# Spectral mixing with the weights as the moving operand, its results passed to synthesis through DRAM

### What does this kernel compute?

```python
xf = jnp.fft.rfft(x, axis=-1) * (2.0 * jnp.pi / nlon)
x_spec = jnp.einsum('lmt,bctm->bclm', pct * w, xf)                                  # analysis
wc = weights[..., 0] + 1j * weights[..., 1]                                         # (128, 128, 32, 32) complex
out_block = jnp.einsum('bilm,iolm->bolm', x_spec[:, :, :32, :32], wc[:, :, :32, :32])  # mixing
xf_out = jnp.einsum('lmt,bclm->bctm', pct, out_spec)                                # synthesis, l and m below 32
out = jnp.fft.irfft(xf_out, n=nlon, axis=-1) * nlon
x = x + out
```

### What does the change do?

In mixing the weights become the moving operand (128 output channels wide) and the 16 values of a degree and order the stationary one, copied by VectorE in two forms: `straight`, and `crossed` with real and imaginary parts exchanged and one of them negated. Both products of a mode are summed in PSUM, on 16 partitions at one of four offsets. VectorE copies each half of a degree to `mix_out`, and ScalarE's queue stores it to DRAM, ordered by sample. The two weight buffers are reloaded each after its own mixes. In synthesis the gather, the turns and the copies to `by_l` are gone; `by_l` has two buffers, which GpSimd's queue loads from DRAM, two samples ahead of the loop.

```diff
+    mixed_spec = nc.dram_tensor("mixed_scratch", (2, B, MODES, MODES, P), F32).ap()
...
-            spec = sb("spec", [P, L, MODES, 2, B])
+            spec_scope = ExitStack()
+            spec = spec_scope.enter_context(nc.sbuf_tensor("spec", [P, L, MODES, 2, B], F32))
 
...
                 sb, ps, sem = alloc(scope)
                 LL = 2
+                SB = 2 * B
                 wl = [sb(f"wl{i}", [P, P, LL, RI_M]) for i in range(2)]
-
-                obank = [[ps(f"obank{l}_{c}", [P, MODES, 2, B]) for c in range(2)] for l in range(LL)]
+                straight = [sb(f"straight{i}", [P, MODES, 2, B]) for i in range(2)]
+                crossed = [sb(f"crossed{i}", [P, MODES, 2, B]) for i in range(2)]
+                mix_out = sb("mix_out", [P, 4, P])
+
+                obank = [[ps(f"obank{l}_{c}", [P, 4, P]) for c in range(2)] for l in range(LL)]
                 w_loaded = [sem(f"w_loaded{i}") for i in range(2)]
-                mixed, mixed_out = sem("mixed"), sem("mixed_out")
+                out_stored = sem("out_stored")
+                mixed, mixed_out, turned_in = sem("mixed"), sem("mixed_out"), sem("turned_in")
                 block = scope.enter_context(nc.Block(name="mixing"))
                 w_rows = weights.rearrange("i o l m c -> i o l (m c)")
+                mixed_rows = mixed_spec.rearrange("s b l m o -> (s b) l m o")
                 LOADS = L // LL
-                OUT_STEPS = 3
+                QUADS = 4
 
                 @block.sync
                 def _(sp):
-                    with sp.Fori(0, LOADS // 2) as t:
+                    for i in range(2):
+                        sp.dma_start(wl[i][:], w_rows[:, :, i * LL:(i + 1) * LL, :]).then_inc(w_loaded[i], 16)
+                    with sp.Fori(0, LOADS // 2 - 1) as t:
                         for i in range(2):
-                            sp.wait_ge(mixed, t * (2 * LL))
-                            sp.dma_start(wl[i][:], w_rows[:, :, bass.ds((t * 2 + i) * LL, LL), :]).then_inc(w_loaded[i], 16)
+                            sp.wait_ge(mixed, (t * 2 + i + 1) * (LL * 2))
+                            sp.dma_start(wl[i][:], w_rows[:, :, bass.ds((t * 2 + 2 + i) * LL, LL), :]).then_inc(w_loaded[i], 16)
 
                 @block.tensor
                 def _(pe):
@@ -1168,35 +1177,62 @@
                         for i in range(2):
                             pe.wait_ge(w_loaded[i], t * 16 + 16)
                             for l in range(LL):
-                                pe.wait_ge(mixed_out, (t * 2 + i) * (OUT_STEPS * LL))
-                                for m in range(MODES):
-                                    part = spec[:, bass.ds((t * 2 + i) * LL + l, 1), m, :, :].rearrange("p a s b -> p (a s b)")
-                                    for c in range(2):
-                                        mm = nc.tensor.matmul(obank[l][c][:, m].rearrange("p s b -> p (s b)"),
-                                                              wl[i][:, :, l, 2 * m + c], part, start=True, stop=True)
-                                mm.then_inc(mixed, 1)
+                                n = (t * 2 + i) * LL + l
+                                pe.wait_ge(turned_in, n * 3 + 3)
+                                for c in range(2):
+                                    pe.wait_ge(mixed_out, n * 2 + c + 1)
+                                    for r in range(QUADS):
+                                        for q in range(4):
+                                            m = 16 * c + 4 * r + q
+                                            to = obank[l][c][32 * r:32 * r + SB, q, :]
+                                            nc.tensor.matmul(to, straight[l][:, m].rearrange("p s b -> p (s b)"), wl[i][:, :, l, 2 * m],
+                                                             start=(q == 0), stop=False, skip_group_check=True)
+                                            mm = nc.tensor.matmul(to, crossed[l][:, m].rearrange("p s b -> p (s b)"), wl[i][:, :, l, 2 * m + 1],
+                                                                  start=False, stop=True, skip_group_check=True)
+                                    mm.then_inc(mixed, 1)
 
                 @block.vector
                 def _(dve):
-                    with dve.Fori(0, LOADS // 2) as t:
-                        for i in range(2):
-                            for l in range(LL):
-                                n = (t * 2 + i) * LL + l
-                                out = spec[:, bass.ds(n, 1), :, :, :].rearrange("p a m s b -> p (a m) s b")
-                                dve.wait_ge(mixed, n + 1)
-                                nc.vector.tensor_copy(out.rearrange("p m s b -> p m (s b)"),
-                                                      obank[l][0][:].rearrange("p m s b -> p m (s b)")).then_inc(mixed_out, 1)
-                                dve.wait_ge(mixed_out, n * OUT_STEPS + 1)
-                                nc.vector.tensor_tensor(out[:, :, 0], out[:, :, 0], obank[l][1][:, :, 1], ALU.subtract).then_inc(mixed_out, 1)
-                                nc.vector.tensor_tensor(out[:, :, 1], out[:, :, 1], obank[l][1][:, :, 0], ALU.add).then_inc(mixed_out, 1)
-
+                    def take(part, l):
+                        nc.vector.tensor_scalar(straight[l][:].rearrange("p m s b -> p m (s b)"), part.rearrange("p m s b -> p m (s b)"),
+                                                1.0, None, ALU.mult).then_inc(turned_in, 1)
+                        nc.vector.tensor_scalar(crossed[l][:, :, 0, :], part[:, :, 1, :], -1.0, None, ALU.mult).then_inc(turned_in, 1)
+                        nc.vector.tensor_scalar(crossed[l][:, :, 1, :], part[:, :, 0, :], 1.0, None, ALU.mult).then_inc(turned_in, 1)
+
+                    for l in range(LL):
+                        take(spec[:, l], l)
+                    for l in range(LL):
+                        for c in range(2):
+                            nc.vector.memset(obank[l][c][:], 0.0).then_inc(mixed_out, 1)
+                    with dve.Fori(0, L // LL) as t:
+                        for l in range(LL):
+                            n = t * LL + l
+                            for c in range(2):
+                                dve.wait_ge(mixed, n * 2 + c + 1)
+                                dve.wait_ge(out_stored, (n * 2 + c) * (16 * QUADS))
+                                nc.vector.tensor_copy(mix_out[:], obank[l][c][:]).then_inc(mixed_out, 1)
+                            nxt = (n + LL) & (L - 1)
+                            take(spec[:, bass.ds(nxt, 1), :, :, :].rearrange("p a m s b -> p (a m) s b"), l)
+
+                @block.scalar
+                def _(act):
+                    with act.Fori(0, L) as n:
+                        for c in range(2):
+                            act.wait_ge(mixed_out, n * 2 + c + 5)
+                            for r in range(QUADS):
+                                first = 16 * c + 4 * r
+                                act.dma_start(mixed_rows[:, bass.ds(n, 1), first:first + 4, :].rearrange("p a m o -> p (a m) o"),
+                                              mix_out[32 * r:32 * r + SB]).then_inc(out_stored, 16)
+                    act.wait_ge(out_stored, 2 * 16 * QUADS * L)
+
+
+            spec_scope.close()
...
-                picked = sb("picked", [P, 2, MODES, L])
-                by_l = sb("by_l", [L, MODES, 2, P])
+                by_l = [sb(f"by_l{i}", [L, MODES, 2, P]) for i in range(2)]
...
-                NT = 2 * MODES // 4
                 NZ = MODES // 2
+                SETS = min(2, B)
+                by_l_loaded = [sem(f"by_l_loaded{i}") for i in range(2)]
...
+                by_l_rows = mixed_spec.rearrange("s b l m o -> b l m s o")
+
                 @block.gpsimd
                 def _(pool):
-                    with pool.Fori(0, NG // NR) as t:
-                        for i in range(NR):
-                            pool.wait_ge(S["y_added"], t * (2 * NR) + 2 * i + 2)
-                            pool.dma_start(y_rows[:, bass.ds((t * NR + i) * RG, RG), :], out[i][:]).then_inc(stored[i], 16)
+                    for s in range(SETS):
+                        for c in range(2):
+                            pool.dma_start(by_l[s][:, :, c, :], by_l_rows[s, :, :, c, :]).then_inc(by_l_loaded[s], 16)
+                    with pool.Fori(0, B // SETS) as bb:
+                        for s in range(SETS):
+                            b = bb * SETS + s
+                            with pool.Fori(0, GPS // NR) as j:
+                                t = b * (GPS // NR) + j
+                                for i in range(NR):
+                                    pool.wait_ge(S["y_added"], t * (2 * NR) + 2 * i + 2)
+                                    pool.dma_start(y_rows[:, bass.ds((t * NR + i) * RG, RG), :], out[i][:]).then_inc(stored[i], 16)
+                            pool.wait_ge(S["z_done"], b * NZ + NZ)
+                            for c in range(2):
```

(74 more changed lines are left out.)

### Where does the old version spend its time?

One profiled execution on the slowest core, in us unless ns is written; L12 is line 12 of the kernel. 1 busy time (PEld: TensorE's weight loads), 2 busy tenths in 40 slices (PEclk: granted clock), 3 DMA queues, 4 the chain that ended last, 5 costly groups with the idle time before them and its releaser, 6 DMA issues. The chain is left out here.

```text
span 19008.0 us, 370546 instructions
## 1 busy us (share of the span) xinstructions
PE 17786.7 (94%) x124807; PEld 15303.5 (81%) x125834; DVE 15228.4 (80%) x20080; ACT 7711.3 (41%) x14158; POOL 6747.1 (35%) x3601
## 2 busy tenths in 40 slices
PE   6799999999999999999999999999999988877788
PEld 5688888888888888888888888888888878877766
DVE  7899999999999999999999999999999931100033
ACT  0344444444444444444444444444444432200033
POOL 0344444444444444444444444444444410000011
PEclk9899999999999999999999999999999965555589
DMA  8000000000000001000000000000000023344367
GB/s 291 29 31 31 33 33 31 32 34 31 31 32 34 31 31 35 31 31 32 34 31 31 32 34 31 32 34 31 31 32 34 31 82 96 97 117 112 114 249 275
DMA packets 894534, 1149.54 MB, mean 60 GB/s; under 512 B 38000, under 2 KB 762992, under 8 KB 894192
## 3 DMA queue, kind: packets, MB, share of 16 engines
q1 hardware_dynamic: 857648, 1015.01, 16.4%
q0 software_dynamic: 36864, 134.23, 1.7%
HBM read 880.66 MB, written 268.44 MB: 60 GB/s over the span
## 5 line engine op out<-in xcount | busy, mean ns | idle before, releaser
L493 POOL TENSOR_TENSOR prod_old<-prod_old,co_src 128x512 f32<-128x512 f32 x1537 | 2173.0, 1414 | 3598.3 <-DVE minus_dab L582 2303.6
L886 PE MATMUL cbank<-conv_w,convin 128*128 128x128 f32 x24720 | 3093.7, 275 | 53.9
L886 PEld LDWEIGHTS cbank<-conv_w,convin 128*128 128x128 f32 x24720 | 3003.4, 192 | 38.7 <-issue 0.7
L924 PE MATMUL sum_bank<-mats,prod_c 128*128 128x128 f32 x20504 | 2686.6, 274 | 119.2 <-DVE prod_c L579 119.2
L924 PE MATMUL sum_bank<-mats,prod_w 128*128 128x128 f32 x20504 | 2686.3, 274 | 17.2
L579 DVE TENSOR_TENSOR prod_c<-co_cross,h_bank 128x1020 f32<-128x1020 f32 (+1 forms) x4100 | 2625.8, 681 | 0.0
L804 ACT COPY h_turned<-sum_bank 128x512 f32<-128x512 f32 x2051 | 1200.8, 585 | 3351.4 <-PE sum_bank L924 3351.4
L924 PEld LDWEIGHTS sum_bank<-mats,prod_c 128*128 128x128 f32 x20504 | 2296.6, 141 | 240.3 <-DVE prod_c L579 240.1
L579 DVE TENSOR_TENSOR prod_w<-co_cross,h_bank 128x1024 f32<-128x1024 f32 x2050 | 2483.3, 1211 | 0.0
L924 PEld LDWEIGHTS sum_bank<-mats,prod_w 128*128 128x128 f32 x20504 | 2295.4, 141 | 137.9 <-DVE prod_w L579 137.9
L493 POOL TENSOR_TENSOR s<-x,norm_scale 128x1536 f32<-128x1536 f32 x258 | 889.9, 3449 | 2442.1 <-ACT f L737 1883.9
(11 more groups left out here) (153 smaller groups left out, 30794.7 us busy)
## 6 DMA issues: line engine op xcount, KB each, us to landing
x<-in_x SPq DMA_DIRECT2D x515, 512.0 KB, 4.2
stat_rows<-in_x SPq DMA_DIRECT2D x256, 512.0 KB, 4.9
x_scratch<-x_tile SPq DMA_DIRECT2D x256, 512.0 KB, 2.6
an_rows<-x_scratch SPq DMA_DIRECT2D x256, 512.0 KB, 3.8
wl<-in_L_conv_weights SPq DMA_DIRECT2D x16, 8192.0 KB, 55.7
sy_rows<-x_scratch SPq DMA_DIRECT2D x256, 512.0 KB, 6.1
y<-sy_out POOLq DMA_DIRECT2D x256, 512.0 KB, 6.8
x<-in_x SPq DMA_DIRECT2D x518, 128.0 KB, 3.7
```

The costliest lines, as they stand in the source:

```text
L493: nc.gpsimd.tensor_tensor(out, a, b, op).then_inc(done, 1)
L886: mm = nc.tensor.matmul(cbank[:, :, :, g4 * CB:(g4 + 1) * CB], convin[:, g, dx:dx + P], conv_w[:, g, dx], start=False, stop=(g4 == NB_ // ...
L924: mm = nc.tensor.matmul(bank[:, h, r], tile[:, r, h * HALF:(h + 1) * HALF], mat(through), is_transpose=True, start=(start and h == 0 and r ...
```

### How fast was the old version?

| what | value |
|---|---|
| median of three runs | 19002.92 us (19001.92 to 19003.64) |
| profiled execution, its own time | 19009.84 us |
| its span | 19008.0 us |
| TensorE busy over the span | 17786.7 us (94%) |
| VectorE busy over the span | 15228.4 us (80%) |
| mixing: matmuls, busy time | 4096, 890.9 us |
| mixing: TensorE idle until a weight load landed | 311.2 us |
| weight load (8 MB), issue to landing | 36.6 to 78.4 us, median 55.7 us |
| store of four output rows (512 KB), issue to landing | 6.8 us |

### What happened to the run time?

Run time went down by 3.0%.

The changed kernel takes 18422.48 us (median of four runs, 18421.6 to 18431.99) against 19003.28 us before: a ratio of 0.9695, 95% interval 0.9678 to 0.9712, so 581 us less. The profiled execution has a span of 18419.9 us.

The account below looks back on a forecast made before the run. The prediction took mixing to be bound by alternating weight loads and mixes, not by one engine. Sum: 19003 - 567 (mixing) - 86 (synthesis) = 18350 us, 18643 at half clock; likeliest 18365, range 18310 to 18660 us.

Parts of the forecast that it names:

- Loads overlap with mixing: Mixing: reloading each buffer once used up removes the common wait; sixteen loads of 37 us take 600 us.
- The clock decides: Mixing: clock rises from 0.50 with 65% chance, cutting matmuls per load from 55.7 to about 35 us; 567 us saved.
- Its other branch, half the clock: Mixing: clock stays at 0.50, matmuls keep 55.7 us per load; stage 943 us, 274 saved, kernel 18643 us.
- Mixing bound by its loads: Mixing at the risen clock: 600 + 35 + 15 for stores is 650 us, 567 saved.
- Synthesis: Synthesis: each sample loses 10.7 us before its first Legendre matmul, 86 us in eight samples; replacing loads charged nothing.
- Stores in series: Mixing: 64 stores from one buffer each queue 37 us behind a weight load; mixing 2400 us, kernel 20100; slower 0.04.

### Why the prediction held, and where its account failed

The kernel became faster by 581 us, 3.05%, because mixing went from 1217 to 705 us and synthesis from 1052 to 978 us. The main causes are two gains in mixing of about equal size: weight loads that no longer stop TensorE (252 us), and matmuls that run at the same time where their results go to different partition offsets of PSUM (some 225 us). The time lies 57 us above the 18365 us forecast and inside the range of 18310 to 18660 us. For mixing that was partly luck: one of its two steps was wrong, and an effect that the forecast didn't have stood in for it.

**Loads overlap with mixing: right.** Before, the reloads of both weight buffers waited for the same mixes; the forecast was that loads and mixes overlap once each buffer is reloaded after its own. With that alone done to the kernel before, it took 18749 us, 252 us less; with that alone undone in the changed kernel, 18692 us, 270 us more. TensorE's idle time for weights went from 311.2 to 41.5 us, the first load.

**"The clock decides": wrong, and this is the step that failed.** The forecast said that the clock would rise from 0.50 to 1.00, that a matmul instruction would then take 130 ns, the mixing of one load 35 us, and that the loads of 37 us would bind the stage. The clock did rise, to 0.99, but not for the reason given, that mixing now uses 128 rows of TensorE: the old operands used 128 rows too, and with only the reloading changed they stayed at 0.50 over 917 us. What raised it, no run separates. And the rise brought nothing: matmul instructions of one partition offset start every 217 ns, at 0.50 and at 1.00 alike. The 130 ns came from transposes whose moving operand is contiguous; here its elements lie 512 bytes apart. With the moving operand read contiguously (which multiplies other weights than the reference, at the same count), the instructions start every 109 ns at 1.00, mixing shrinks by another 82 us, and the kernel takes 18339 us. So the strided read took all that the clock gave. The Trainium skill, "SBUF — State Buffer", section "Specifications (TRN2)", says that SBUF reads at full bandwidth only when accesses hit a 16-byte line at least twice; a step of 512 bytes never does. The trace agrees with the direction: 217 against 109 ns at 1.00. At 0.50 hardly any such cost shows: 34 strided instructions in 5.6 us, 38 contiguous ones in 6.0 us (at 0.52), 165 and 158 ns each. That the 16-byte lines are the reason, and not another cost of the step, no run separates.

**What stood in for the clock: work on two partition offsets at once.** By 217 ns each, the 4096 instructions take 889 us, no less than the 891 us before. They took 664, because the results go to four partition offsets, which is possible now that a result has 16 partitions instead of 128: at each change of offset the last mode of one and the first of the next run together, 16 instructions in the time of 12. With all results on one offset, where they overwrite each other but nothing else differs, the kernel took 18647 us, 224 us more, and TensorE 217 ns for each. The Trainium skill, "TensorEngine Tiling (Array Packing)", section "Key Properties", says that different tiles, parts of the array that are each tied to partitions of their own, can execute weight loads and matmuls in parallel; the trace agrees, with four instructions in 0.61 us where one offset has two. The forecast did not think of this, and without it the time would have been at the slow end of its range. Its other branch, half the clock, put 943 us for mixing; with the overlap the stage would have run as it did at either clock, as far as the few microseconds at 0.50 show.

**Mixing bound by its loads: wrong.** 650 us was forecast and 705 came, 55 us more: a load's mixing takes 41.5 us and a load lands in 38.0, and TensorE has no pause to speak of after the first load (664 us busy in 665.5). This is most of the miss.

**Synthesis: right, somewhat too large.** 86 us was forecast, 74 came. The distance between samples fell by 12 us, more than the 10.7 us forecast, but a gain was forecast for all eight samples, and nothing was charged for the loads from DRAM. The first sample waits for its load and starts its Legendre matmuls 18 us into the stage, as late as before; and the kernel ends with a reload that no sample reads, so that its last output store is issued 10.8 us before the end instead of 4.0 us. No run changed synthesis alone.

**Stores in series: no harm here.** The forecast's way to a slower kernel was that the 64 halves of the mixed result are stored in series from one buffer, each behind 37 us of weight loading. They landed in 4.7 us (median; 1.6 to 14.6), and VectorE's 373 us of waiting were hidden by TensorE. They are not far off: once the contiguous read made TensorE faster, VectorE waited 506 us for the stores and TensorE 138 us for VectorE.

The account of the 581 us: by the runs, 252 us from reloading each buffer after its own use and some 225 us from the overlap of partition offsets; by the profile alone, 27 us of waiting for VectorE between loads, which the old order keeps when only the reloading is changed and the new one doesn't have, and 74 us in synthesis. They add to 578.

### What carries over to other kernels?

A matmul instruction's price can't be taken over from rows with another access pattern: at the full clock the moving operand's stride alone made 217 ns out of 109. Before a forecast is built on the clock, look for a stretch that runs the same instruction at both clocks; where the count is the same, the clock is not what binds. And a stationary operand of few columns, 16 here, is worth more when neighbouring instructions write to different 32-partition offsets than when they stay on one.

### What did the runs show of the hardware that had not been expected?

Matmuls of 16 stationary columns on different 32-partition offsets run at the same time, each at its own pace of 217 ns, without any instruction that asks for it: the mean went from 217 to 162 ns with one change of offset in every 16 instructions. They don't keep the order of the program there: it issues two instructions with `straight` and two with `crossed` in turn, and at a change of offset the trace has four of the first and then four of the second. Two strided streams read together didn't slow each other down, as rows of four begin no further apart than rows of two (0.43 us). A TensorE that worked nearly without pause stayed at a granted clock of 0.50 with the old operands (917 us of mixing with only the reloading changed), while the new ones had 0.99; the reason stays open.
